# The mixing stage of a fused token kernel: another order within a step, one product for transposes and gate logits, row tiles for keys and values

### Which function is being tuned?

```python
h = h + attn(_layernorm(h))                # 64 samples, 384 tokens, 64 channels
h = h + ffn(_layernorm(h))

# attn: 16 heads of 4 channels, linear attention
q, k, v = split(x @ W_qkv.T + b_qkv)
k = w * (k - mean) / (std + EPS) + b       # over the 4 channels of a head; v the same
kv = einsum('bhnd,bhne->bhde', k, v) / HW
ret = einsum('bhnd,bhde->bhne', q, kv) + x
out = gelu(ret @ W_proj.T + b_proj) + x

# ffn: 16 experts, two for each token
logits = x @ gate_w + gate_b
top_probs, top_idx = top_k(softmax(logits), 2)
out = sum over the two of  share * (silu(x @ w1[e]) * (x @ w2[e])) @ w3[e]
```

### What was edited?

- The order of the parts within a step is changed on TensorE, ScalarE, VectorE and GpSimd.
- An identity matrix (`turn`) is packed beside the gate weights. One product of 160 columns for each tile of 128 tokens gives the transposed tokens and the gate logits, in one bank (`p_cent2`); the gate bias is one product for the three tiles. The logits are read from that bank, and the next centring product into it waits for `e_at`.
- Keys and values: one bank for each sample instead of one for tiles; the product of each sample uses half of the rows (64 channels) with `tile_position`. Its bias comes first, in one product for a bank.
- The product of values and keys has 129 columns instead of 256: the constant block of the key bias becomes one column of ones, and the bias is multiplied in through `kv_fix[:, 1, :]`.
- The table set with Gelu is loaded at the end of a step on ScalarE, and the other one right after the Gelu.

```diff
@@ TensorE, attention and gate
-                            mm(p_first[:, 0:2 * P], kv_n[:, t, 2, :], kv_n[:, t, 0:2, :], start=(t == 0), stop=(t == T3 - 1), skip_group_check=True)
-                            last = mm(p_first[:, 2 * P:3 * P], W("kv_ln_b")[:, P:2 * P], kv_n[:, t, 0, :], start=False, stop=(t == T3 - 1), skip_group_check=True)
+                            mm(p_first[:, 0:P + 1], kv_n[:, t, V_AT:V_AT + P], kv_n[:, t, 0:P + 1], start=(t == 0), stop=(t == T3 - 1), skip_group_check=True)
+                            last = mm(p_first[:, 2 * P:3 * P], W("kv_ln_b")[:, P:2 * P], kv_n[:, t, 0:P], start=False, stop=(t == T3 - 1), skip_group_check=True)
...
                     if on[4]:
                         pe.wait_ge(s["c_added"], d + 1)
                         wait(pe, s["d_lo"], d)
+                        read("e_at", e + 1)
                         mm(p_cent2[:, 0:TOK], K("center"), mixed[:, (u - 4) % 2, :], start=True, stop=True).then_inc(s["d_cent"], 1)
...
                         pe.wait_ge(s["d_xn"], d + 1)
-                        read("g_address", g + 1)
-                        read("f_over", f + 1)
-                        read("e_at", e + 1)
                         for t in range(T3):
-                            out = p_second[:, 32 * t:32 * t + 32]
-                            mm(out, xn2[:, t:TOK:T3], W("gate"), start=True, stop=False)
-                            last = mm(out, H16("ones16"), n.bias_parts[:, 4 * C:4 * C + 32], start=False, stop=True)
-                        last.then_inc(s["d_logits"], 1)
-                        for t in range(T3):
-                            last = turn(p_cent2[:, P * t:P * t + P], xn2[:, t:TOK:T3], K("ident"))
-                        last.then_inc(s["d_xt"], 1)
+                            mm(p_cent2[:, X_W * t:X_W * t + X_W], xn2[:, t:TOK:T3], turn_and_gate, start=(t == 0), stop=(t == T3 - 1), skip_group_check=True)
+                        mm(p_cent2[:, 0:T3 * X_W].rearrange("p (t w) -> p t w", t=T3)[:, :, P:X_W], H16("ones16"),
+                           n.bias_parts[:, 4 * C:4 * C + 32].unsqueeze(1).broadcast_to([P, T3, 32]), start=False, stop=True,
+                           skip_group_check=True).then_inc(s["d_logits"], 1)
@@ TensorE, keys and values
                         pe.wait_ge(s["a_xn"], a + 1)
                         wait(pe, s["b_n"], a)
+                        for smp in range(2):
+                            mm(p_kv[smp][:, 0:T3 * P], H16("ones16"),
+                               n.bias_parts[:, 0:4 * C].rearrange("p (a s c) -> p a s c", a=2, s=2)[:, :, smp, :].unsqueeze(1).broadcast_to([P, T3, 2, C]),
+                               start=True, stop=True)
+                        pe.sem_inc(s["b_go"], 1)
                         for t in range(T3):
-                            out = (p_kv0 if t < 2 else p_kv1)[:, 256 * (t % 2):256 * (t % 2) + 256]
-                            mm(out, xn[:, u % 4, P * t:P * t + P], n.mkv[:, :, :, :].rearrange("p a b c -> p (a b c)"),
-                               start=True, stop=False)
-                            last = mm(out, H16("ones16"), n.bias_parts[:, 0:4 * C], start=False, stop=True)
+                            for smp in range(2):
+                                half = slice(C * smp, C * smp + C)
+                                last = mm(p_kv[smp][:, P * t:P * t + P], xn[half, u % 4, P * t:P * t + P], n.mkv[half, :, smp, :],
+                                          start=False, stop=True, tile_position=(C * smp, 0), skip_group_check=True)
                         last.then_inc(s["b_kv"], 1)
@@ ScalarE, tables
                         A(gel[:, :], p_first[:, 0:TOK], ACT.Gelu, bias=proj_bias[:, (u - 3) % 2:(u - 3) % 2 + 1]).then_inc(s["c_gelu"], 1)
+                        nc.scalar.preload_act_table_set("natural_log_exp_and_others")
...
-                    nc.scalar.preload_act_table_set("natural_log_exp_and_others")
...
+                        if not isinstance(j, int) or j + 1 < PAIRS + 3:
+                            nc.scalar.preload_act_table_set("gelu_and_others")
@@ VectorE, keys times values
-                        V.tensor_tensor(kv_w[:, :, :], p_first[:, 0:3 * P].rearrange("p (k e) -> p k e", k=3), n.kv_fix[:, :, :], ALU.mult).then_inc(s["c_w"], 1)
+                        V.tensor_tensor(kv_w[:, 0:3:2, :], p_first[:, :].rearrange("p (k e) -> p k e", k=2)[:, :, 0:P], n.kv_fix[:, 0:3:2, :], ALU.mult)
+                        V.tensor_tensor(kv_w[:, 1, :], p_first[:, P:P + 1].broadcast_to([P, P]), n.kv_fix[:, 1, :], ALU.mult).then_inc(s["c_w"], 1)
```

More of the change, by code:

```diff
@@ L1062, in mixing @@
         p_cent, p_cent2, p_kv0, p_kv1, p_first, p_second, p_third, p_fourth = bank
+        p_kv = (p_kv0, p_kv1)
         T3 = TOK // P
@@ L1072, in mixing @@
         xn2 = sb("xn2", [P, TOK])
-        kv_sq = sb("kv_sq", [P, T3, 4 * C])
+        kv_sq = sb("kv_sq", [P, 2, T3, 2 * C])
         kv_ss, kv_log, kv_std, kv_eased, kv_inv = (sb(x, [P, T3 * C]) for x in ("kv_ss", "kv_log", "kv_std", "kv_eased", "kv_inv"))
-        kv_n = sb("kv_n", [P, T3, 3, P])
+        V_AT = P + 4
+        kv_n = sb("kv_n", [P, T3, 2 * V_AT])
         kv_w = sb("kv_w", [P, 3, P])
@@ L1117, in mixing @@
         K = lambda name: n.f[:, F32_AT[name][0]:F32_AT[name][1]]
+        turn_and_gate = n.w[:, W_AT["turn"][0]:W_AT["gate"][1]]
+        X_W = P + 2 * E_N
+        logits_of = lambda r: p_cent2[:, X_W * (r // 2) + P + E_N * (r % 2):X_W * (r // 2) + P + E_N * (r % 2) + E_N]
+        turned_x = p_cent2[:, 0:T3 * X_W].rearrange("p (t w) -> p t w", t=T3)[:, :, 0:P]
+        by_tile = lambda t: t.rearrange("p (t s) c -> p t s c", t=T3)
         H16 = lambda name: n.h[:, F16_AT[name][0]:F16_AT[name][1]]
@@ L1182, in body @@
                         last.then_inc(s["f_count"], 1)
+                    if on[0]:
+                        wait(pe, s["a_xn"], a)
+                        mm(p_cent[:, 0:TOK], K("center"), n.tokens[:, a, :], start=True, stop=True).then_inc(s["a_cent"], 1)
+                    if on[4]:
+                        pe.wait_ge(s["c_added"], d + 1)
+                        wait(pe, s["d_lo"], d)
+                        read("e_at", e + 1)
+                        mm(p_cent2[:, 0:TOK], K("center"), mixed[:, (u - 4) % 2, :], start=True, stop=True).then_inc(s["d_cent"], 1)
                     if on[2]:
@@ L1188, in body @@
                         for t in range(T3):
-                            mm(p_first[:, 0:2 * P], kv_n[:, t, 2, :], kv_n[:, t, 0:2, :], start=(t == 0), stop=(t == T3 - 1), skip_group_check=True)
-                            last = mm(p_first[:, 2 * P:3 * P], W("kv_ln_b")[:, P:2 * P], kv_n[:, t, 0, :], start=False, stop=(t == T3 - 1), skip_group_check=True)
+                            mm(p_first[:, 0:P + 1], kv_n[:, t, V_AT:V_AT + P], kv_n[:, t, 0:P + 1], start=(t == 0), stop=(t == T3 - 1), skip_group_check=True)
+                            last = mm(p_first[:, 2 * P:3 * P], W("kv_ln_b")[:, P:2 * P], kv_n[:, t, 0:P], start=False, stop=(t == T3 - 1), skip_group_check=True)
                         last.then_inc(s["c_m"], 1)
+                    if on[4]:
+                        pe.wait_ge(s["d_sq"], d + 1)
+                        read("g_wide", g + 1)
+                        read("c_gcopy", c1)
+                        read("f_shift", f)
+                        mm(p_fourth[:, 0:TOK], K("average"), sq2[:, :], start=True, stop=True).then_inc(s["d_var"], 1)
                     if on[0]:
@@ L1195, in body @@
                         mm(p_third[:, 0:TOK], K("average"), sq1[:, :], start=True, stop=True).then_inc(s["a_var"], 1)
+                    if on[4]:
+                        read("c_w", c1 + 1)
+                        read("c_gelu", c2 + 1)
+                        for t in range(T3):
+                            last = turn(p_first[:, P * t:P * t + P], mixed[:, (u - 4) % 2, t:TOK:T3], K("ident"))
+                        last.then_inc(s["d_ht"], 1)
+                    if on[2]:
+                        pe.wait_ge(s["c_w"], c1 + 1)
+                        read("d_log", d + 1)
+                        read("f_shift", f)
+                        for k in range(3):
+                            mm(p_fourth[:, 0:P], kv_w[:, k, :], W("mproj"), start=(k == 0), stop=False)
+                        mm(p_fourth[:, 0:P], n.kv_const[:, :], W("mproj"), start=False, stop=True).then_inc(s["c_g"], 1)
                     if on[7]:
                         read("f_over", f + 1)
-                        read("e_at", e + 1)
                         for r in range(R):
@@ L1210, in body @@
                     if on[4]:
[L1211 to L1222, removed]
@@ L1236, in body @@
-                    if on[4]:
-                        pe.wait_ge(s["d_xn"], d + 1)
-                        read("g_address", g + 1)
-                        read("f_over", f + 1)
-                        read("e_at", e + 1)
-                        for t in range(T3):
```

(148 more changed lines are left out.)

56 lines of the change are left out of this document (11 added, 45 removed).

### What does the profiler show before the change?

How to read it: one execution, slowest core, us unless ns; L and a number is a source line. 1 busy time by engine, 2 the same in 40 slices (tenths; PEclk the granted TensorE clock), 3 DMA queues, 4 the chain that set the end, 5 groups by cost and what they waited for, 6 DMA issues and landing times. The chain is left out here.

```text
span 1987.4 us, 42323 instructions
## 1 busy us (share of the span) xinstructions
PE 1662.9 (84%) x12394; PEld 998.8 (50%) x12395; DVE 1515.6 (76%) x4238; ACT 1136.3 (57%) x1868; POOL 1086.9 (55%) x1260
## 2 busy tenths in 40 slices
PE   4887858899998999989578888889872899999997
PEld 2555532222222222222256666667651788888886
DVE  5999948999999999999337777777761666666664
ACT  2888855666666666665366666666640444444443
POOL 0000036766766667675104666666665577777776
PEclk9888869999999999999699999999975999999999
DMA  7565711323223232230200000000001222222221
GB/s 168 129 138 115 225 52 43 128 86 111 101 86 125 84 116 95 89 123 1 43 1 9 30 29 27 30 28 28 28 31 42 65 65 62 67 69 71 69 59 31
DMA packets 117628, 143.97 MB, mean 72 GB/s; under 512 B 16462, under 2 KB 103361, under 8 KB 113296
## 3 DMA queue, kind: packets, MB, share of 16 engines
q1 hardware_dynamic: 101136, 123.34, 21.7%
q0 software_dynamic: 16384, 19.37, 3.1%
HBM read 101.70 MB, written 45.09 MB: 74 GB/s over the span
## 5 line engine op out<-in xcount | busy, mean ns | idle before, releaser
L1785 POOL DMA_INDIRECT out_h<-y,x_rows x320 | 314.5, 983 | 140.0 <-issue 93.6
L1010 POOL TENSOR_TENSOR tree<-xs 128x1024 f32<-128x1024 f32 x64 | 151.4, 2366 | 255.4 <-POOLq L75 252.8
L1730 ACT ACTIVATE act<-p_h 128x512 f32<-128x512 f32 x160 | 95.5, 597 | 248.2 <-PE p_h L1688 248.2
L867 ACT ACTIVATE w_wide<-p_w 128x1024 f32<-128x1024 f32 x128 | 131.2, 1025 | 180.2 <-PE p_w L752 178.4
L1530 POOL DMA_INDIRECT pages<-rows,place_i x192 | 194.4, 1013 | 67.7 <-issue 66.8
L1762 DVE SCALAR_TENSOR_TENSOR hid<-p_h,x_rows,act 128x128 f32<-128x128 f32 x640 | 180.2, 344 | 36.3 <-ACT act L1730 31.3
L1712 PE MATMUL p_y<-w,hid_t 128*128 x1280 | 176.8, 279 | 21.1 <-issue 19.2
L1688 PE MATMUL p_h<-w,xt 128*128 x1280 | 168.5, 273 | 12.5 <-DVE hid L1762 9.2
L1712 PEld LDWEIGHTS p_y<-w,hid_t 128*128 128x128 f32 x1280 | 155.2, 190 | 39.4 <-issue 39.2
L741 PE MATMUL p_kv<-xs,wk 64*64 64x512 f32 x1024 | 140.4, 619 | 35.7 <-DVE qk L953 34.5
L938 DVE TENSOR_TENSOR w_wide<-p_kv,w_wide 128x1024 f32<-128x1024 f32 x128 | 153.1, 1216 | 18.9 <-PE p_kv L741 17.7
(11 more groups left out here) (289 smaller groups left out, 4061.0 us busy)
## 6 DMA issues: line engine op xcount, KB each, us to landing
xs<-in_x SPq DMA_DIRECT2D x32, 2048.0 KB, 8.1
pages<-pad SPq DMA_DIRECT2D x16, 1320.0 KB, 9.3
x_rows<-pages SPq DMA_DIRECT2D x160, 132.0 KB
out_h<-y,x_rows POOLq DMA_INDIRECT x320, 2.2
ids<-in_ids SPq DMA_DIRECT2D x16, 256.0 KB, 5.2
pos<-in_pos SPq DMA_DIRECT2D x16, 256.0 KB, 3.3
pages<-rows,place_i POOLq DMA_INDIRECT x192, 2.3
raw<-in_w SPq DMA_DIRECT2D x4, 512.0 KB, 9.2
```

The lines of the kernel that those rows point to most:

```text
L867: A(w_wide[:, 2 * both:2 * both + 2, smp, :], p_w[:, :].rearrange("p (k x) -> p k x", k=2), ACT.Copy).then_inc(s["wide_copied"], 1)
L1010: G.tensor_tensor(tree1[:, :].rearrange("p (y rowx) -> p y rowx", rowx=128), halves[:, rows, 0, :], halves[:, rows, 1, :], ALU.add).then_i ...
L1785: nc.gpsimd.indirect_dma_start(out=out_rows, out_offset=bass.IndirectOffsetOnAxis(ap=rows[:, uo, j, ROW_NO:ROW_NO + 1], axis=0), in_=y[:, ...
```

### How fast was the old version?

| what | before |
|---|---|
| median of three runs | 1990.18 us (1988.25 to 1991.18) |
| the profiled execution, its own time | 1989.68 us |
| its span in the trace | 1987.4 us |
| TensorE (PE) busy | 1662.9 us, 84% of the span |
| VectorE (DVE) busy | 1515.6 us, 76% |
| ScalarE (ACT) busy | 1136.3 us, 57% |
| GpSimd (POOL) busy | 1086.9 us, 55% |
| mean granted TensorE clock | 0.941 |
| L741, products of the windows stage on 64x64 tiles, the first of its two groups | 1024 instructions, mean 619 ns each, 140.4 us busy in all |

### What was expected?

The prediction took TensorE to bound the old mixing step and VectorE the new one, at 12.5 us. Saving 2.1 us over about 34 steps' worth gives 71 us, so 1920 us, range 1893 to 1952.

### Faster or slower?

The edit saved 2.2% of the run time.

The changed kernel takes 1945.08 us (median of four runs, 1940.17 to 1948.36) against 1989.22 us for the kernel before (also the median of four); the ratio is 0.9776, 95% interval 0.9753 to 0.9799. It is 44 us faster.

The account below looks back on a forecast made before the run.

Parts of the forecast that it names:

- TensorE bounds the old step: Mixing stage before the change: TensorE limits the step, busy 12.8 us of 14.63, with VectorE close behind at 11.3.
- TensorE loses 1.9 us a step: Mixing stage: three product savings of 0.7, 0.5 and 0.7 us bring TensorE's step to about 10.9 us.
- the key-value product: TensorE, mixing stage: cutting this product from 256 to 129 columns a tile saves 0.7 us a step.
- the key-value projections on row halves: TensorE, mixing stage: projections costing 1.76 us a step become overlapping pairs on two row halves, saving 0.7 us.
- gate logits, their bias and the transposes together: TensorE, mixing stage: merging gate logits and transposes into one product, plus one bias product, saves 0.5 us a step.
- VectorE then sets the period: Mixing stage after the change: VectorE's 11.3 us, hardly changed, plus 1.2 us of waits makes a step of 12.5 us.
- The ring through the shared bank: Mixing stage: centring product waits for the previous pair's top-two search, closing a loop of TensorE, ScalarE and VectorE work.
- 1.2 us of waits: Mixing stage: allowance per step for waits, added to VectorE's 11.3 us.
- Row halves that do not overlap: Slower case, mixing stage: no overlap and the shared-bank ring give a 15 us step, 2005 us in all; slower 0.05.
- The fill and drain gaining less: Start and end of the mixing pipeline save less than steady steps, so savings count over about 34 steps' worth.
- 2.1 us a step: Mixing stage: forecast saving per step, from 14.63 us to 12.5 us.

### Why the prediction held in direction and range, and which step failed

The main cause of the result: the steady step of the mixing stage fell from 14.82 to 13.67 us and stopped there, because 13.67 us is the length of GpSimd's own serial program; together with a faster fill of the pipeline this gives the 44 us. With one of GpSimd's six row sends taken out of the changed kernel the steady step fell to 12.83 us and the kernel to 1927.59 us, while the same cut left the step of the kernel before at 14.83 us.

- **TensorE bounds the old step: right in substance.** In eleven steady steps the kernel before took 14.83 us each, with TensorE busy for 13.19, while GpSimd waited for VectorE for about 1.7. With the new products alone, in the old order, the step came down to 13.42 us. The old step was thus a loop of waits in which those products lie, and not a matter of the order alone; which engines close that loop was not tried. The prediction's 12.8 us of TensorE and 11.3 of VectorE are too small, as it multiplied the busy share of the steady stretch by a mean interval (14.63 us) that holds the shorter ones of the fill: whole steady steps give 13.19 and 11.62.
- **TensorE loses 1.9 us a step: over-sized.** It fell from 13.19 to 11.79 us, 1.4 less. Line by line the terms were about met or exceeded: the key-value product fell by 0.65 us (0.7 forecast), the key-value projections on row halves by 0.8 (0.7), and gate logits, their bias and the transposes together from 2.38 to 1.45 (0.5). But the lines overlap in time, and what single lines lose does not add up to what the engine loses.
- **"VectorE then sets the period", 12.5 us: this step failed.** GpSimd set it, at 13.67 us. The prediction compared the busy times of TensorE and VectorE and left GpSimd out, which was busy for only 65% of the steady stretch. But GpSimd's idle time was mostly its own: a gap stands before most sends (0.3 us, or up to 0.67), and many of its small operations wait about 0.2 us for the one before. Only 1.7 us of a step were waits for another engine, so the trace before already gave an estimate of GpSimd's floor, 14.82 - 1.7 = 13.1 us, 0.6 under what it then took. The Trainium skill, "Perfetto Trace Analysis", section "Identifying the Most-Contended Engine", takes the engine of highest occupancy for the most contended one, and judges TensorE by other measures; by that rule it would be VectorE after the change (86.47 of 100 us), but GpSimd at 71.60 set the step, and the measurement decides. The Trainium skill, "Perfetto Trace Analysis", section "GPSIMD Engine Instruction", advises timing GpSimd by the spacing of its starts; this trace agrees that lengths alone say too little: three sends in a row start 1.40 and 1.48 us apart, while the first two count as busy for 1.09 and 1.18 us.
- **The ring through the shared bank (the centring product waits for the top-two search of the pair before), and 1.2 us of waits in it: about right, but hidden.** With one of the six sends taken out of the changed kernel the step was 12.83 us, 0.3 above the forecast; TensorE waited 1.6 us at a time for the top-two search, and VectorE was idle for 12.96 - 11.93 = 1.0 us a step. In the changed kernel itself the ring shows in the three intervals of 12.64 to 12.68 us behind the loop's branch, where VectorE's wait for GpSimd, 1.71 to 2.0 us in the other steady steps, is nothing or, once, 0.66.
- **Row halves that do not overlap as the way to a slower kernel: did not happen.** 168 such products fill 13.1 us; as many of the same width on all rows fill 21.0. It would not have mattered much: with row halves and the narrow product both undone, the steady step was still 13.67 us and the kernel took 1949.95 us.
- **"The fill and drain gaining less": half wrong.** Of the 31 intervals from step to step the first eight, the fill, gained 19.2 us, 2.4 each, against 1.15 for a steady one; the drain gained nothing (93.0 and 94.5 us). In most of the fill GpSimd has no rows to send yet (in the changed kernel its first send starts at 1061.75 us, just behind the seventh of the eight intervals), so its floor is absent. With the new order but the old key-value product and projections on all rows the fill took 94.1 us, with the new products in the old order 105.0, so most of its 19.2 us comes with the order. Which of the moved parts shortens it was not tried. TensorE's granted clock also differs there: in the three stretches of 20 us from 1000 to 1060 us it was 0.84, 1.00 and 0.85 before and 1.00, 0.91 and 1.00 after, and what part of the gain that is stays open.

The sum came to 71 us because 2.1 us a step were counted; the floor left 1.15 us a step, 26.9 us for the 23 steady intervals, and the fill gave 19.2. That the time lay in the forecast range is in part luck: had the fill gained 1.15 us an interval like the steady steps, 9.2 us instead of 19.2, the kernel would have taken about 1955 us by this estimate, above the range's end of 1952.

The two halves of the change do not add up. The new order with the merged gate product and the merged biases, but the old key-value product and projections on all rows, gave 40.6 us of gain (1990.54 - 1949.95), the new products in the old order 34.4 (1990.54 - 1956.11), both together 44 us. The steady step stands on GpSimd in all three kernels: from 1300 to 1400 us it waited for other engines for 0.6, 4.6 (3.8 of them once, behind the loop's branch) and 0.3 us. That their 23 intervals take so nearly the same, 316.2, 316.0 and 316.4 us, is in part chance: in the old order the step is 13.42 us, but the two intervals at the loop's branch are longer (18.09 and 16.00 us, against 17.59 and 14.54 in the changed kernel).

### What carries over to other kernels?

Ask of every engine in a software pipeline, the idle-looking ones too, how long a step is without its waits for other engines: period minus those waits, not busy time, is an estimate of its floor (13.1 us here, 13.42 and 13.67 measured), and gaps ahead of a send or between dependent small operations belong to the engine. Before shortening two engines by several cuts, find the next floor, since beyond it the cuts replace each other instead of adding up. Taking one piece of work from the suspected engine, in the kernels before and after alike, shows where it bounds.

### What did the runs show of the hardware?

- A small VectorE operation can last six times its length while GpSimd adds two tensors. One line of GpSimd and two of VectorE in one step of the kernel after (start, length):

```profile
1347.78 1.00 POOL L1566 TENSOR_TENSOR tokens<-tokens,xn 128x384 f32 x1
```

```profile
1347.83 0.99 DVE L1400 TENSOR_TENSOR high<-best_at 128x6 f32<-128x6 uint32 x1
1348.75 0.16 DVE L1401 TENSOR_TENSOR low<-best_at 128x6 f32<-128x6 uint32 x1
```

  `high` and `low` are alike, yet the first takes 0.99 us: it starts just behind GpSimd's add and ends with it. The Trainium skill, "SBUF — State Buffer", section "Who interferes with whom", says that a VectorE instruction with two inputs in SBUF contends with a GpSimd instruction that reads SBUF; this trace agrees, 0.99 us against 0.16. What it costs the step was not measured by itself.
- The interval in which the loop's backward branch falls, taken once in the stage, is longer by about 4 us in both kernels (18.55 against 14.82 us before, 17.59 against 13.67 after), and the steps behind it catch up only in part.
